# Batch-norm factors of a graph stack split in two, and the last stores moved to another queue

## The chip, the cores and the metric

The kernel runs on one core of one Trainium2 chip. The metric is the device time of one execution in microseconds; the median of three runs is compared. Engines are named as in the profile: PE (matrix products and transposes), DVE (vector), ACT (scalar), POOL (GpSimd), SP (issues DMAs only).

## What is computed

There are B = 16 graphs of N = 1024 nodes with H = 1024 features and E = 4 experts. A router picks one expert per graph. Each graph goes through two products, then a batch norm over all graphs of one expert, relu, a residual and a layer norm per node:

```python
scores = x.mean(axis=1) @ router_w + router_b
top1 = jnp.argmax(scores, axis=-1)
W = expert_w[top1]
support = jnp.einsum('bnh,bhk->bnk', x, W)
out = jnp.einsum('bnm,bmk->bnk', adj, support)
# s, ss, cnt: sums of out, of out*out, and counts, over the graphs of each expert
mean = s / cnt
var = ss / cnt - mean * mean
y = (out - m) * inv * bn_gamma[top1] + bn_beta[top1]   # m, inv: mean, 1/sqrt(var+eps) of the graph's expert
x = layernorm(x + relu(y))
```

## The kernel before, in words

**Products.** Each graph has two runs of seven steps (a product of 2 x 2 blocks in seven block products; `STEPS` = 7, `ALL` = 14). A step has two operand pairs u = 0, 1; `pair` (L404) issues 24 matmuls for one pair (operands split in a high and a low part). ACT makes the high parts (L530, L549), DVE the sums and the low parts (L723, L760, L763). The result is kept transposed: features on the partitions, C = 8 chunks of 128 features, nodes along the row. The batch norm's sums come from `accum_out` of the copies (`sums_of`). For the last graph (B - 1) they go to `last_sums` [P, 2, C, 2]: sum and sum of squares, chunk, and half j of the nodes. Chunks 0 to 3 (HC = 4) are the low half of the features, 4 to 7 the high half. The last block to be finished is chunks 0 to 3 of node half 1: four PSUM banks, copied by ACT one by one (L567, in `evacuate`) after `pairs_done`, each then squared on DVE (`square_last`, L936).

**Factors.** In the last graph's second run DVE does `experts_of_graphs` at step 8 and `totals_before` (L916 to L926) at step 10, between operand preparations: sums of the other 15 graphs by expert. After the last product follow, all on DVE with the power on POOL (L380, L382): `square_last`, `moments_of_last`, `moments_of_experts`, `factors_of_last`, and later `factors_of_graphs` (L969 to L978), which makes `scale` and `shift` for the 15 graphs. It stands between the two halves of unit 0. `then` (L891) makes DVE wait for its own last instruction. `bn_var` tells POOL to begin, `bn_inverse` tells DVE that it is done, `bn_ready` tells ACT.

**Output stage.** The outputs of the 15 other graphs wait in DRAM (`outT`). The stage has 32 units of 512 nodes. Unit 0 and 1 are the halves of the last graph and lie in slots 4 and 5, still in SBUF; units 2 to 31 take slots 0 to 5 in turn, five cycles of six (`CYCLES`). A unit needs two 1 MB loads of `outT` (L303) and two of x (L306), and ends in two 1 MB stores of y (L671). Its steps: relu with the factors on ACT (L646, `relu_piece`, or `relu_last` for units 0 and 1), 32 transposes on PE into four PSUM tiles (L484, `turn_unit`), add of x and statistics on DVE (L1007, L1010, L1015, L1019, L1020, `add_and_measure`, twice per unit), power and product on POOL (L388, L391), normalise on ACT (L667), DMA issue on ACT (L671). ACT goes relu of the next unit's half h, then normalise and store of this unit's half h. PE waits for `relu_done` (for unit 0 after 8 relus of 256 columns), for later units after both halves, and for `tile_added` of the PSUM tile that it reuses.

**SP's queue** holds all loads in program order. A slot's `outT` loads wait for `tile_turned` of the unit before it in the slot, its x loads for `y_stored` of that unit's halves. The first 20 loads are issued before or at the end of the last product. The last cycle's ACT code (L690 to L695) and the first two units' (L673 to L684) stand outside the loop.

## Time and profile before

| | us |
|---|---|
| median of 3 runs (lowest, highest) | 2929.17 (2929.05, 2929.22) |
| profiled execution, its own time | 2928.95 |
| its span, first to last instruction | 2927.2 |
| granted PE clock, mean of the span | 0.949 of full speed |
| busy: PE, DVE, ACT, POOL | 2639.8, 2517.5, 1668.2, 227.3 |
| DMA moved | 528.97 MB, mean 181 GB/s |

Busy time is read against the span: PE is busy for 90% of it. In forty slices of the span PE stands at 9 tenths until slice 34 and at 4 from then on, while the DMA row goes from 4 to 9 tenths. These are the products and the output stage. A row of the timeline gives start, length, engine, line and operation; in brackets stands how long the engine was idle before and what ended that. SPq and ACTq are DMA issues of SP and ACT.

### The profile page before, as it was taken

The page shows a single profiled execution, that of the slowest core. Times are in us where ns is not written, and L with a number is a line of the kernel's source. Part 1 is how long each engine was busy: PE and PEld are TensorE (multiplying, and loading weights), DVE is VectorE, ACT ScalarE, POOL GpSimd, SP SyncE. Part 2 cuts the span into 40 slices and gives each one's busy share as a digit, 9 for nine tenths or more (in the row PEclk, how much of TensorE's full clock was granted, in tenths as well). Part 3 has the DMA queues.
Part 4 walks back from the last instruction along what each step waited for, and adds up shares of the span by engine and source line. Part 5 has one row for each costly group of instructions (what it writes and reads, how often), then busy time and mean ns, then how long its engine had stood idle before and what let it go on. Part 6 is the DMA issues. An engine that isn't in the chain of part 4 may idle for free.

```text
span 2927.2 us, 37111 instructions
## 1 busy us (share of the span) xinstructions
PE 2639.8 (90%) x11843; PEld 2203.1 (75%) x11843; DVE 2517.5 (86%) x2808; ACT 1668.2 (57%) x1829; POOL 227.3 (8%) x282
## 2 busy tenths in 40 slices
PE   8999999999999999999999999999999997444443
PEld 7888888888888888888888888888888886333443
DVE  8988989898989898989898989898898985777776
ACT  4554555555555546554646464546455555777775
POOL 1101010101010000000000000010101001111111
PEclk9999999999999999999999999999999998666676
DMA  6645454555545454545454545454545437999997
GB/s 195 158 154 126 143 122 151 118 168 115 172 111 167 112 154 127 159 122 146 134 131 148 129 136 133 148 117 154 126 139 126 139 121 269 384 414 413 413 414 318
DMA packets 268749, 528.97 MB, mean 181 GB/s; under 512 B 15986, under 2 KB 77618, under 8 KB 268722
## 3 DMA queue, kind: packets, MB, share of 16 engines
q1 hardware_dynamic: 186402, 328.87, 34.9%
q0 software_dynamic: 32384, 67.12, 12.8%
q10 hardware_dynamic: 49936, 132.65, 11.7%
q8 instruction: 13, 0.21, 0.0%
q14 instruction: 14, 0.11, 0.0%
HBM read 398.56 MB, written 130.02 MB: 181 GB/s over the span
## 4 chain that ended last, share of the span: by engine, by line
PE 83%; SPq 9%; DVE 3%; ACT 2%; DMA 2%; issue 1%; POOL 0%; ACTq 0%; DVEq 0%; POOLq 0%
PE acc L411 82%; SPq L306 6%; SPq L303 3%; ACT x_piece L667 1%; DMA out<-outT_scratch 1%; DVE x_piece L1007 1%; DVE ln_stats L1010 1%; DMA l<-in_x 1%; ACT out L646 0%; ACT zT L646 0%; PE acc L484 0%; DMA out_y<-x_piece 0%; DVE l L723 0%; POOL ln_mean_etc L388 0%; DVE s_lo L760 0%
## 5 line engine op out<-in xcount | busy, mean ns | idle before, releaser
L411 PE MATMUL acc<-t_hi,s_hi 128*128 128x512 f32 x3584 | 1394.8, 389 | 0.6 <-DVE t_lo L763 0.6
L411 PE MATMUL acc<-t_hi,s_lo 128*128 128x512 f32 x3584 | 1394.2, 389 | 0.0
L411 PE MATMUL acc<-t_lo,s_hi 128*128 128x512 f32 x3584 | 1394.2, 389 | 0.0
L411 PEld LDWEIGHTS acc<-t_hi,s_hi 128*128 128x128 f32 x3584 | 672.7, 188 | 141.2 <-DVE t_lo L763 1.1
L411 PEld LDWEIGHTS acc<-t_hi,s_lo 128*128 128x128 f32 x3584 | 672.7, 188 | 139.9
L411 PEld LDWEIGHTS acc<-t_lo,s_hi 128*128 128x128 f32 x3584 | 672.7, 188 | 139.4
L760 DVE TENSOR_TENSOR s_lo<-l,s_hi 128x1024 fp32r<-128x1024 f32 x384 | 467.4, 1217 | 242.3 <-ACT s_hi L530 241.0
L530 ACT ACTIVATE s_hi<-l 128x1024 fp32r<-128x1024 f32 x384 | 404.5, 1053 | 334.2 <-PE acc L411 325.7
L549 ACT ACTIVATE t_hi<-zT 128x1024 fp32r<-128x1024 f32 x192 | 201.4, 1049 | 121.2 <-DVE zT L723 121.2
L707 DVE STREAM_TRANSPOSE adjT<-adj_raw 128x1024 f32<-128x1024 f32 x120 | 258.3, 2153 | 0.0
L549 ACT ACTIVATE t_hi<-adjT 128x1024 fp32r<-128x1024 f32 x192 | 201.8, 1051 | 86.3 <-DVE adjT L723 86.3
L763 DVE TENSOR_TENSOR t_lo<-zT,t_hi 128x1024 fp32r<-128x1024 f32 x192 | 234.4, 1221 | 0.0
L763 DVE TENSOR_TENSOR t_lo<-adjT,t_hi 128x1024 fp32r<-128x1024 f32 x192 | 234.1, 1219 | 0.0
L1007 DVE TENSOR_TENSOR x_piece<-x_piece,acc 128x1024 f32<-128x1024 f32 x128 | 154.9, 1210 | 90.3 <-PE acc L484 90.1
L573 ACT ACTIVATE zT<-acc 128x2048 f32<-128x2048 f32 x80 | 149.7, 1872 | 111.2 <-PE acc L411 111.2
L530 ACT ACTIVATE s_hi<-s_sum 128x1024 fp32r<-128x1024 f32 x64 | 68.0, 1063 | 251.4 <-DVE s_sum L723 251.4
L573 ACT ACTIVATE out<-acc 128x2048 f32<-128x2048 f32 x64 | 120.7, 1886 | 149.8 <-PE acc L411 149.8
L667 ACT ACTIVATE x_piece<-x_piece,ln_mean_etc 128x1024 f32<-128x1024 f32 x128 | 151.4, 1230 | 65.9 <-POOL ln_mean_etc L391 65.9
L1010 DVE BATCH_NORM_STATS2 ln_stats<-x_piece 128x6 f32<-128x512 f32 x256 | 164.7, 685 | 4.4
L356 POOL DMA_DIRECT2D out<-in_x x109 | 116.2, 1086 | 622.0 <-DMA out<-in_x 590.5
L484 PE MATMUL acc<-ident,out 128*128 128x128 f32 x384 | 71.4, 365 | 102.9 <-ACT out L646 102.9
L723 DVE TENSOR_TENSOR l<-l,l 128x1024 f32<-128x1024 f32 x128 | 149.9, 1212 | 0.0
(109 smaller groups left out, 1895.1 us busy)
## 6 DMA issues: line engine op xcount, KB each, us to landing
out<-in_x POOLq DMA_DIRECT2D x128, 512.0 KB, 5.6
l<-in_L_gnn_expert_w SPq DMA_DIRECT2D x64, 1024.0 KB, 5.1
x_piece<-in_x SPq DMA_DIRECT2D x64, 1024.0 KB, 20.4
out_y<-x_piece ACTq DMA_DIRECT2D x64, 1024.0 KB, 9.0
l<-in_x SPq DMA_DIRECT2D x63, 1024.0 KB, 6.1
adj_raw<-in_adj SPq DMA_DIRECT2D x480, 128.0 KB, 4.1
outT_scratch<-out ACTq DMA_DIRECT2D x60, 1024.0 KB, 5.4
zT<-outT_scratch SPq DMA_DIRECT2D x20, 1024.0 KB, 18.1
```

What stands on the lines that cost most here:

```text
L306: sp.dma_start(x_pieces[s][h][:], x_pairs[pair]).then_inc(x_in[s][h], 16)
L411: last = pe.matmul(acc[bank_set][:, i, :], st[q][:, t, rows], mv[q][:, t, :], start=(first and t == 0 and n == 0), stop=(close and t == 1 ...
L530: act.activation(s_hi[q][:], source, ACT.Copy).then_inc(hi_ready, 1)
L549: act.activation(t_hi[q][:], source, ACT.Copy).then_inc(hi_ready, 1)
L573: act.activation(quarter(dest, i2, j2), acc[(run + s) % 2][:], ACT.Copy).then_inc(act_evac, 1)
L667: last = act.activation(row, row, ACT.Identity, bias=ln_shift[s][:, 2 * h + t:2 * h + t + 1], scale=ln_scale[s][:, 2 * h + t:2 * h + t + 1])
L707: dve.transpose(adjT[:, :, c * P:(c + 1) * P].rearrange("p c (i r) -> p c i r", r=QUADRANT), raw[:].rearrange("p i (r c) -> p c i r", r=QU ...
L723: dve.tensor_tensor(dest, a, c, op).then_inc(combined, 1)
L760: dve.tensor_tensor(s_lo[q][:], source, s_hi[q][:].bitcast(F32), ALU.subtract).then_inc(lo_ready, 1)
L763: dve.tensor_tensor(t_lo[q][:], source, t_hi[q][:].bitcast(F32), ALU.subtract).then_inc(lo_ready, 1)
L1007: dve.tensor_tensor(row, row, tile_ps[t], ALU.add).then_inc(tile_added, 1)
L1010: last = dve.bn_stats(ln_stats[h][:, t % 2, half, :], row[:, half * BANK:(half + 1) * BANK])
```

## The change

It has three parts.

1. `totals_before` moves from step 10 to step 9 of the last run and also scales the totals; a new `factors_before` stands at step 10 and makes `scale` and `shift` of the 15 graphs for the experts from the other graphs' totals, with the totals of the last graph's own expert set to zero there. `factors_of_graphs`, `moments_of_experts` are gone; `factors_after` adds the last graph's factors to the graphs of its expert.
2. For the last graph's own factors the high chunks are finished before `square_last`, the low ones after it. PE signals the first three banks of its last pair (`last_banks`), and ACT copies bank by bank. ACT begins with the relu of unit 0's high chunks over all 512 columns, then the low ones in two halves; the relus of unit 2 move between unit 0's and unit 1's normalise.
3. In the last cycle of the output stage ACT only normalises; the twelve stores are issued by SP, after all its loads, each waiting for `y_ready`.

Cut where "..." stands. The functions `moments`, `moments_of_last`, `moments_of_experts`, the old `factors_of_last` and `factors_of_graphs` are removed.

```diff
-last_sums, last_total = small("last_sums", [P, 2, C, 2]), small("last_total", [P, 2, C])
-last_sq = small("last_sq", [P, C])
+last_sums = small("last_sums", [P, 2, C, 2])
+minus_sq = small("minus_sq", [P, E * C])
+
+of_last_expert, other_expert = small("of_last_expert", [P, B]), small("other_expert", [P, E])
...
+def store_rows(queue, pair, s, h):
+    queue.dma_start(y_pairs[pair], x_pieces[s][h][:]).then_inc(y_stored[s][h], 16)
...
+        i = CYCLES - 1
+        for s in range(SLOTS):
+            for h in range(2):
+                sp.wait_ge(y_ready, (i * SLOTS + 2 + s) * 2 + (h + 1))
+                store_rows(sp, i * 2 * SLOTS + 2 * s + h, s, h)
...
         pool.wait_ge(bn_var, 1)
-        pool.tensor_tensor(of_last[:, 1], of_last[:, 1], minus_half[:, 0], ALU.pow).then_inc(bn_inverse, 1)
-        pool.wait_ge(bn_var, 2)
         pool.tensor_tensor(var, var, minus_half[:], ALU.pow).then_inc(bn_inverse, 1)
+        for n, half in ((2, HIGH), (3, LOW)):
+            pool.wait_ge(bn_var, n)
+            pool.tensor_tensor(of_last[:, 1, half], of_last[:, 1, half], minus_half[:, 0, half],
+                               ALU.pow).then_inc(bn_inverse, 1)
...
+LOW, HIGH = slice(0, HC), slice(HC, C)
...
-        def pair(bank_set, step, u):
+        def pair(bank_set, step, u, banks=None):
...
+                    if banks is not None and t == 1 and i < HC - 1:
+                        last.then_inc(banks, 1)
             last.then_inc(pairs_done, 1)
...
-                    pair(bank_set, run * STEPS + s, u)
+                    ends = isinstance(b, int) and (b, run, s, u) == (B - 1, 1, STEPS - 1, 1)
+                    pair(bank_set, run * STEPS + s, u, last_banks if ends else None)
...
-            by_rows = isinstance(n, int) and n == 0
+            first = n if isinstance(n, int) else 2
...
-                    if by_rows and t % 2 == 0 and c == 0:
-                        pe.wait_ge(relu_done, t // 2 + 1)
-                    if not by_rows and t == 0 and c % HC == 0:
-                        pe.wait_ge(relu_done, n * 2 + (c // HC + 1))
+                    if first == 0 and t % 2 == 0 and c == 0:
+                        pe.wait_ge(relu_done, t // 2 + 2)
+                    if first == 1 and t == 0 and c == 0:
+                        pe.wait_ge(relu_done, 5)
+                    if first > 1 and t == 0 and c % HC == 0:
+                        pe.wait_ge(relu_done, n * 2 + (c // HC + 2))
...
-            act.wait_ge(pairs_done, pairs_after(b, j, 1))
+            by_bank = isinstance(b, int) and (b, j) == (B - 1, ALL - 1)
+            if not by_bank:
+                act.wait_ge(pairs_done, pairs_after(b, j, 1))
             if run and s == 6:
                 act.sem_inc(carried, 1)
                 for c in range(HC):
+                    if by_bank and c < HC - 1:
+                        act.wait_ge(last_banks, c + 1)
+                    elif by_bank:
+                        act.wait_ge(pairs_done, pairs_after(b, j, 1))
                     last = act.activation(out[:, c, HALF:N], acc[(run + s) % 2][:, c, :], ACT.Copy,
                                           accum_out=sums_of(b, c, 1))
                     if isinstance(b, int) and c < HC - 1:
...
-        def normalise_and_store(n, s, h, pair):
+        def normalise(n, s, h):
...
+
+        def normalise_and_store(n, s, h, pair):
+            normalise(n, s, h)
             act.wait_ge(y_ready, n * 2 + (h + 1))
-            act.dma_start(y_pairs[pair], x_pieces[s][h][:]).then_inc(y_stored[s][h], 16)
+            store_rows(act, pair, s, h)
 
         act.wait_ge(bn_ready, 1)
-        for h in range(2):
-            rows = slice(2 * h * P, 2 * (h + 1) * P)
-            relu_last(4, 0, rows)
-            relu_last(4, 1, rows).then_inc(relu_done, 1)
-        for h in range(2):
-            relu_last(5, h).then_inc(relu_done, 1)
-            normalise_and_store(0, 4, h, 4 * last + h)
+        relu_last(4, 1).then_inc(relu_done, 1)
         act.wait_ge(bn_ready, 2)
         for h in range(2):
-            relu_piece(0, 0, h)
+            relu_last(4, 0, slice(2 * h * P, 2 * (h + 1) * P)).then_inc(relu_done, 1)
+        for n in (1, 0):
+            relu_last(5, n).then_inc(relu_done, 1)
+        normalise_and_store(0, 4, 0, 4 * last)
+        act.wait_ge(bn_ready, 3)
+        relu_piece(0, 0, 0)
+        normalise_and_store(0, 4, 1, 4 * last + 1)
+        relu_piece(0, 0, 1)
+        for h in range(2):
             normalise_and_store(1, 5, h, 4 * last + 2 + h)
...
-                normalise_and_store(i * SLOTS + 2 + s, s, h, i * 2 * SLOTS + 2 * s + h)
+                normalise(i * SLOTS + 2 + s, s, h)
...
+            then(dve.tensor_scalar(of_last[:, 0:2], of_last[:, 0:2], last_count[:], None, ALU.mult))
+            of_graph = bn_scratch[:, 0:B * E].rearrange("p (b e) -> p b e", b=B)
+            then(dve.tensor_tensor(of_graph, is_expert[:].rearrange("p e b -> p b e"),
+                                   is_last.unsqueeze(1).to_broadcast([P, B, E]), ALU.mult))
+            then(dve.tensor_reduce(of_last_expert[:], of_graph, AX_X, ALU.add))
+            then(dve.tensor_scalar(other_expert[:], is_last, -1.0, 1.0, ALU.mult, ALU.add))
+
+            then(dve.tensor_tensor(totals, totals, count_of, ALU.mult))
+            variance(mean, var, minus_sq[:].rearrange("p (e c) -> p e c", e=E))
+
+        def variance(first, second, scratch):
+
+            then(dve.scalar_tensor_tensor(out=scratch, in0=first, scalar=-1.0, in1=first, op0=ALU.mult,
+                                          op1=ALU.mult))
+            dve.scalar_tensor_tensor(out=second, in0=scratch, scalar=BN_EPS, in1=second, op0=ALU.add,
+                                     op1=ALU.add).then_inc(bn_var, 1)
+
+        def factors_before():
+
+            products = bn_scratch[:].rearrange("p (b c e) -> p b c e", e=E, b=B)
+            expert_of = is_expert[:].rearrange("p e b -> p b e").unsqueeze(2).to_broadcast([P, B, C, E])
+            dve.wait_ge(bn_inverse, 1)
+            then(dve.tensor_tensor(var, var, gamma_beta[:, 0], ALU.mult))
+            then(dve.tensor_tensor(mean, mean, var, ALU.mult))
+            then(dve.tensor_tensor(mean, gamma_beta[:, 1], mean, ALU.subtract))
+            then(dve.tensor_tensor(totals, totals,
+                                   other_expert[:].unsqueeze(1).unsqueeze(3).to_broadcast([P, 2, E, C]), ALU.mult))
+            for table, own in ((var, scale), (mean, shift)):
+                then(dve.tensor_tensor(products, expert_of,
+                                       table.rearrange("p e c -> p c e").unsqueeze(1).to_broadcast([P, B, C, E]),
+                                       ALU.mult))
+                then(dve.tensor_reduce(own[:], products, AX_X, ALU.add))
+
+        def add_last(half, j):
+
+            then(dve.scalar_tensor_tensor(out=of_last[:, 0:2, half], in0=last_sums[:, :, half, j],
+                                          scalar=last_count[:], in1=of_last[:, 0:2, half], op0=ALU.mult,
+                                          op1=ALU.add))
+
+        def factors_of_last(n, half):
+            variance(of_last[:, 0, half], of_last[:, 1, half], minus_sq[:, 0:HC])
+            dve.wait_ge(bn_inverse, n)
+            then(dve.tensor_tensor(last_scale[:, half], of_last[:, 1, half], of_last[:, 2, half], ALU.mult))
+            then(dve.tensor_tensor(last_shift[:, half], of_last[:, 0, half], last_scale[:, half], ALU.mult))
+            then(dve.tensor_tensor(last_shift[:, half], of_last[:, 3, half], last_shift[:, half], ALU.subtract))
+            dve.sem_inc(bn_ready, 1)
+
+        def factors_after():
+
+            products = bn_scratch[:, 0:B * C].rearrange("p (b c) -> p b c", b=B)
+            for own, table in ((last_scale, scale), (last_shift, shift)):
+                then(dve.tensor_tensor(products, of_last_expert[:].unsqueeze(2).to_broadcast([P, B, C]),
+                                       own[:].unsqueeze(1).to_broadcast([P, B, C]), ALU.mult))
+                then(dve.tensor_tensor(table[:], table[:], products, ALU.add))
+            dve.sem_inc(bn_ready, 1)
...
-            dve.wait_ge(squared, (B - 1) * C + (LAST_SQUARES + 1))
...
+            if j == STEPS + 2:
+                totals_before()
             if j == STEPS + 3:
-                totals_before()
+                factors_before()
+        dve.wait_ge(squared, (B - 1) * C + (LAST_SQUARES + 1))
+        add_last(HIGH, 0)
+        add_last(HIGH, 1)
+        add_last(LOW, 0)
+        factors_of_last(2, HIGH)
         square_last()
-        moments_of_last()
-        moments_of_experts()
-        factors_of_last()
+        add_last(LOW, 1)
+        factors_of_last(3, LOW)
+        factors_after()
...
                 add_and_measure(n, 4 + n, h, 16)
-                if (n, h) == (0, 0):
-                    factors_of_graphs()
```

## Rows read from the trace of the kernel before

**Rows 1.** Windows after the last product; last three columns PEclk, DMA share, GB/s.
```profile
2468.00:2500.00 32.00, 13.19 (x73) 11.78 (x74) 25.47 (x47) 24.00 (x33) 5.23 (x9) 0.71 0.65 224
2500.00:2898.00 398.00, 173.02 (x921) 159.39 (x919) 307.17 (x571) 294.93 (x338) 50.20 (x113) 0.69 1.03 413
2898.00:2927.20 29.20, 5.94 (x32) 5.30 (x32) 15.84 (x30) 15.13 (x16) 3.39 (x8) 0.65 0.43 173
```

**Rows 2.** Chain that ended last, 2300 us on: start, length, what.
```profile
2407.85 44.05 PE acc L411 x193
2457.24 0.70 ACT out L567 x2
2461.95 1.68 POOL of_last L380
2464.31 4.05 ACT out L646 x8
2470.54 1.23 DVE x_piece L1007
```

**Rows 3.** Timeline of DVE around the last product: start, length, operation, [idle before].
```profile
2433.40 0.31 DVE L916 TENSOR_TENSOR sums<-sums 128x120 f32<-128x120 f32 x1
2438.81 1.23 DVE L760 TENSOR_TENSOR s_lo<-l,s_hi 128x1024 fp32r<-128x1024 f32 x1
2457.96 0.69 DVE L936 SCALAR_TENSOR_TENSOR last_junk<-out 128x512 bf16<-128x512 f32 x1 [9.09 <-ACT out L567]
2459.80 0.69 DVE L936 SCALAR_TENSOR_TENSOR last_junk<-out 128x512 bf16<-128x512 f32 x1
```

**Rows 4.** Timeline of DVE, units 0 to 2.
```profile
2476.14 0.18 DVE L969 TENSOR_TENSOR by_expert_of<-by_expert_of 128x32 f32<-128x32 f32 x1
2480.61 1.22 DVE L1007 TENSOR_TENSOR x_piece<-x_piece,acc 128x1024 f32<-128x1024 f32 x1 [0.23 <-DVE shift L978]
...
2500.11 1.22 DVE L1007 TENSOR_TENSOR x_piece<-x_piece,acc 128x1024 f32<-128x1024 f32 x1 [2.63 <-PE acc L484]
```

**Rows 5.** Timeline of ACT, units 0 to 3.
```profile
2487.38 2.37 ACT L667 ACTIVATE x_piece<-x_piece,ln_mean_etc 128x1024 f32<-128x1024 f32 x2 [3.66 <-POOL ln_mean_etc L391]
...
2498.81 2.36 ACT L667 ACTIVATE x_piece<-x_piece,ln_mean_etc 128x1024 f32<-128x1024 f32 x2
2502.00 2.93 ACT L646 ACTIVATE zT<-zT,shift,scale 128x512 f32<-128x512 f32 x4 [0.83 <-ACT x_piece L667]
```

**Rows 6.** Timeline of SP's queue, the outT loads of unit 7.
```profile
2494.22 1.01 SPq L303 DMA_DIRECT2D out<-outT_scratch  x2
```

**Rows 7.** Timeline of POOL.
```profile
2463.60 5.43 POOL L382 TENSOR_TENSOR by_expert_of<-by_expert_of,minus_half 128x32 f32<-128x32 f32 x1
2477.09 0.82 POOL L391 TENSOR_TENSOR ln_mean_etc<-ln_mean_etc 128x2 f32<-128x2 f32 x1
```

**Rows 8.** Stores of y (L671), all 64: the line on landing.
```profile
DMA to landing us min/median/max: 4.0/9.0/9.8
```

**Rows 9.** The outT loads of unit 27 (L303, 2808 to 2811 us): issue, landing.
```profile
L303 SPq DMA_DIRECT2D zT<-outT_scratch x2: 1027/2979/4931, 2808.5 to 2809.7; - x2
DMA to landing us min/median/max: 17.6/20.7/23.9
```

**Rows 10.** Timeline of ACT, the last six units.
```profile
2837.65 2.93 ACT L646 ACTIVATE zT<-zT,shift,scale 128x512 f32<-128x512 f32 x4 [0.82 <-ACT x_piece L667]
2850.60 0.39 ACTq L671 DMA_DIRECT2D out_y<-x_piece  x1
2859.11 2.93 ACT L646 ACTIVATE out_piece<-out_piece,shift,scale 128x512 f32<-128x512 f32 x4 [0.46 <-ACT x_piece L667]
2864.33 0.38 ACTq L671 DMA_DIRECT2D out_y<-x_piece  x1
...
2898.21 2.93 ACT L646 ACTIVATE out<-out,shift,scale 128x512 f32<-128x512 f32 x4 [5.10 <-DMA out<-outT_scratch]
...
2922.74 0.38 ACTq L671 DMA_DIRECT2D out_y<-x_piece  x1
```

More of the change, by code:

```diff
@@ L198, in graph_layer @@
         x_in, y_stored = ([[sem(f"{n}{s}_{h}") for h in range(2)] for s in range(SLOTS)] for n in ("x_in", "y_stored"))
-        last_copied = sem("last_copied")
+        last_banks, last_copied = sem("last_banks"), sem("last_copied")
         relu_done, tile_turned, tile_added, ln_taken, ln_aggregated, ln_var, ln_scaled, ln_ready, y_ready = (
@@ L938, in square_last @@
                     then(last)
-                    dve.wait_ge(squared, (B - 1) * C + (LAST_SQUARES + 1))
-                def moments(both, count, squares):
-                    then(count)
-                    then(dve.tensor_tensor(squares, both[:, 0], both[:, 0], ALU.mult))
-                    then(dve.tensor_tensor(both[:, 1], both[:, 1], squares, ALU.subtract))
-                    dve.tensor_scalar(both[:, 1], both[:, 1], BN_EPS, None, ALU.add).then_inc(bn_var, 1)
-                def moments_of_last():
-                    then(dve.tensor_tensor(last_total[:], last_sums[:, :, :, 0], last_sums[:, :, :, 1], ALU.add))
-                    then(dve.tensor_tensor(of_last[:, 0:2], of_last[:, 0:2], last_total[:], ALU.add))
-                    moments(of_last[:, 0:2], dve.tensor_scalar(of_last[:, 0:2], of_last[:, 0:2], last_count[:], None,
-                                                               ALU.mult), last_sq[:])
@@ L954, in moments_of_experts @@
-                def moments_of_experts():
-                    products = bn_scratch[:, 0:2 * E * C].rearrange("p (m e c) -> p m e c", m=2, e=E)
-                    then(dve.tensor_tensor(products, last_total[:].unsqueeze(2).to_broadcast([P, 2, E, C]),
-                                           is_last.unsqueeze(1).unsqueeze(3).to_broadcast([P, 2, E, C]), ALU.mult))
-                    then(dve.tensor_tensor(totals, totals, products, ALU.add))
-                    moments(totals, dve.tensor_tensor(totals, totals, count_of, ALU.mult), products[:, 0])
@@ L961, in factors_of_last @@
-                def factors_of_last():
-                    dve.wait_ge(bn_inverse, 1)
-                    then(dve.tensor_tensor(last_scale[:], of_last[:, 1], of_last[:, 2], ALU.mult))
-                    then(dve.tensor_tensor(last_shift[:], of_last[:, 0], last_scale[:], ALU.mult))
-                    dve.tensor_tensor(last_shift[:], of_last[:, 3], last_shift[:], ALU.subtract).then_inc(bn_ready, 1)
-                def factors_of_graphs():
-                    dve.wait_ge(bn_inverse, 2)
-                    then(dve.tensor_tensor(var, var, gamma_beta[:, 0], ALU.mult))
-                    then(dve.tensor_tensor(mean, mean, var, ALU.mult))
-                    then(dve.tensor_tensor(mean, gamma_beta[:, 1], mean, ALU.subtract))
-                    products = bn_scratch[:].rearrange("p (b c e) -> p b c e", e=E, b=B)
-                    expert_of = is_expert[:].rearrange("p e b -> p b e").unsqueeze(2).to_broadcast([P, B, C, E])
-                    for table, own in ((var, scale), (mean, shift)):
-                        then(dve.tensor_tensor(products, expert_of,
-                                               table.rearrange("p e c -> p c e").unsqueeze(1).to_broadcast([P, B, C, E]),
-                                               ALU.mult))
-                        then(dve.tensor_reduce(own[:], products, AX_X, ALU.add))
-                    dve.sem_inc(bn_ready, 1)
```

## The prediction

> **What bounds the kernel now.** The windows come first. The product stage is set by PE: the chain runs there through 193 matmuls in 44.05 us, 0.228 us each, without a gap [rows 2]. Behind it lies a second stage of 32 units, and its windows show three parts: 32 us in which the DMA engines move only 224 GB/s, 398 us at 413 GB/s, and 29.2 us at 173 GB/s [rows 1]. Only the middle looks DMA-bound, so I asked the timelines who waits for whom. In nearly all of it ACT waits for no transfer. One loop sets the pace: relu on ACT, transposes on PE, add and statistics on DVE, power on POOL, normalise on ACT, next relu. It turns in 13.73 us where the code is unrolled (stores at 2850.60 and 2864.33 [rows 10]). One unit moves 4 MB in and 2 MB out, 6.29e6 bytes, which is 15.2 us at 413 GB/s. So the loads fall behind by over 1 us a unit, six slots of prefetch hide that for some 25 units, and only the last units wait: the relu at 2898.21 stood 5.10 us for its load [rows 10]. Two clocks run, then, a compute chain and a DMA stream, and each part of the change must be priced on both. The chain now starts late: between the last matmul (the copies start at 2457.24) and DVE's first add (2470.54) lie 13.3 us of small work [rows 2].
>
> **Step 1, factors of half the features during the product.** The last square on DVE starts at 2459.80 [rows 3] because four copies of 0.6 us follow the last matmul. With copies bank by bank only the fourth still starts at 2457.24, takes 0.70 [rows 2], and the last square starts where now the first one does, at 2457.96 [rows 3]. From the last square's start to POOL's start it is 2.15 us now (2459.80 to 2461.95 [rows 2, 3]); three of six small operations behind the square, 0.21 each, are gone: 1.5, so POOL starts at 2459.5. POOL took 1.68 us for 8 elements per partition and 5.43 for 32 [rows 2, 7], 0.157 per element, so 4 elements take about 1.05. From POOL's end to ACT's first relu it is 0.68 now (2461.95 + 1.68 to 2464.31 [rows 2]); one more semaphore step makes 0.8. First dependent relu: 2461.3 instead of 2464.31, 3.0 us. It takes 4 relus instead of 8 in front of the first transposes, half of 4.05 us [rows 2]: 2.0 more. DVE's first add comes at 2465.5, **5.0 us** earlier.
>
> What this rests on: the factors of the other half need some nine small operations and a power, 3.3 us. DVE sat idle for 9.09 us before 2457.96 [rows 3], that is from 2448.9; ACT's last four squares of about 0.76 follow, to 2452, and the factors are there by 2455.4, in time for ACT at 2457.95. The relu of that half, 4 x 0.73 us (as the 2.93 of [rows 5]), ends at 2460.9, just ahead of 2461.3; were it late, the excess counts in full, bound 0 to 0.5. The four operations behind the last factors (about 1.3 us) end at 2462.6, before PE can begin at 2463.5.
>
> **Step 2, factors of the other experts during the product.** Now they stand on DVE between the two halves of unit 0, from 2476.14 to 2480.61, 4.47 us [rows 4]. Without them the second half starts one pitch after the first; the pitch is 5.60 (2470.54 to 2476.14 [rows 2, 4]). Unit 0, second half: 2471.1 instead of 2480.61, **9.5 us** earlier, and unit 1 the same. The cost goes under the product. The totals now take from 2433.40 to 2438.81 [rows 3], 5.4 us; they move one step up with about 1.4 us more; in their old place stand the factors, about 4.5 us, behind a POOL power of 5.43 [rows 7]. If all of that (9.9 us) fell on the next operand, made at 2438.81 to 2441.2 [rows 3], it would be ready at 2451.1 less the 5.4 us that left that place: 2445.7. PE needs it for its last 24 matmuls, 24 x 0.228 before 2457.1, at 2451.7. The moved totals, 6.8 us long, meet DVE where it waits for ACT's operand copies; if no idle time took them up, the operand would come at 2452.5. Cost zero, cover 6 us; bound 0 to 0.8.
>
> A row on POOL bears on this: its 0.2 us product took 0.82 at 2477.09 [rows 7], ending with a DVE operation on two SBUF tiles, while the 5.43 us power ran beside such DVE operations at 2463.60 and slowed none visibly. The Trainium skill (SBUF — State Buffer, section SBUF: two separate sides) says that such a DVE operation and a GpSimd one hold their shared ports exclusively; by that rule the moved power could wait for DVE's subtractions, some 5 us more. By the sum above the operand would then come at 2450.7, still 1 us early: the rule would use up the cover and no more.
>
> **Step 3, the order of ACT's work at units 1 to 3.** Normalise follows the start of a DVE half by 6.77 (2480.61 to 2487.38 [rows 4, 5]). The relus of unit 2 now go ahead of unit 1's normalise, so DVE goes from unit 1 into unit 2 without the wait of 2.63 [rows 4]. Starts on DVE: 2465.5, 2471.1, 2476.7, 2482.3, then unit 2 at 2487.9 (now 2500.11). Unit 1's last normalise: 2482.3 + 6.77 = 2489.1 (now 2498.81). Unit 3's first relu follows it by 3.19 as now [rows 5]: 2492.3, ending 2495.2. Unit 2's first normalise then starts at 2495.2 (DVE would allow 2494.7); now it is 2500.11 + 6.77 = 2506.88. From here on the loop is the old one, **11.7 us** earlier.
>
> **Step 4, what the DMA stream gains.** Of the 32 us at 224 GB/s, 32 - 32 x 224/413 = 14.6 were idle [rows 1]. The queues are full for good from the outT loads of unit 7 at 2494.22 [rows 6], which stand behind a load that waits for unit 0's second store. That store comes at 2478.8 + 2.4 = 2481.2 (its relu of unit 2 goes first) instead of 2489.8 (2487.38 + 2.4 [rows 5]). The same transfers lie before the point, so the stream gains 8.6 us, bounds 5.0 (what its first request gains) and 11.7. In bytes: 8.6 x 413 = 3550 KB, of which the stores, 150 GB/s and 11.7 us ahead, have 1755; the loads have 1795 at 263 GB/s, **6.8 us ahead**. So the loads lose 4.9 us against the chain. Unit 27's outT load lands at 2809.7 + 23.9 = 2833.6 [rows 9] and is wanted at 2837.65 [rows 10]: 4.05 us of slack become -0.9. A relu late by up to 1.9 us costs nothing, since ACT waits about that long for POOL behind it (6.77 less the relu, product and DMA issue between). Cost of this step: 0, bound 0 to 4.
>
> **Step 5, stores of the last six units behind the last loads.** SP's stores wait in line behind every load; nothing is queued behind them but one another. From the store of unit 26 on (2844.9 - 11.7, about 2834 with the last ACT store landed) all 413 GB/s go to loads. A load piece then takes 2.54 us where it took about 3.9, so the waits of the last units go. They cost now 2850.60 to 2922.74, 72.14 us, less 5 x 13.73: **3.5 us** [rows 10]. ACT also issues no stores there; the gap of 0.46 in front of the relu at 2859.11 [rows 10] closes (with an overlap of 0.1), five times about 0.52: **2.6 us**. Do the held stores clear in time? Loads left at 2834 are those left at 2841 now: 59 us x 413 GB/s to 2900 less eight stores, 16 MB or 39 us, done at 2873. Ten stores at 2.54 are out by 2898.4, and unit 31's first is ready at 2917.2 - 17.7 = 2899.5. One microsecond of margin; then the last store, as now, ends the run 4.5 us after its issue at 2922.74 [rows 10]. SP reacts to a semaphore where ACT ran on: 0.1 lost.
>
> **Sum.** 11.7 + 3.5 + 2.6 - 0.1 = 17.7 us. Span 2927.2 to 2909.5. The profiled execution took 2928.95, 0.22 below the median of 2929.17; taken from the median: **2911.5 us**.
>
> **Rivals.** (A) The loads come late. If the stream gains only its first request's 5.0 us, the loads are (2065 - 1755)/263 = 1.2 us ahead, 10.5 behind the chain; unit 27 waits 4.05 - 10.5 + 1.9 = 4.5 us and the end goes to 2916. For it: many small idle stretches at the start that I moved as a block. Against: each request is released by an event that moves 5 to 12 us.
> (B) The held stores drain slowly. No row shows stores following each other without loads; alone one takes 4.0 us to land, beside loads 9.0 [rows 8]. At 3.5 us each, twelve from 2873 end at 2915 + 1.5, or 2918 for the median; the point is 3.0 us per store. At 4.0, the row's bound, 2921 + 1.5, or 2924.
> (C, slower) The same mechanism further: above 5.0 us per store (210 GB/s, when HBM takes writes from one queue at half the rate of the mixed stream) the end passes 2933 and by over 0.2% the old time. Against: in the middle two queues together run at 413 [rows 1].
> (D) The end hangs on total bytes. Then only the stream's 8.6 us count: 2920.6. The last 29.2 us at 173 GB/s [rows 1] speak against it. The Trainium skill (DMA: Bandwidth & Descriptors, section Issuing engines are not separate DMA queues) says that DMAs run on the same 16 engines whichever engine issues them; by that rule the move of the stores buys no bandwidth, only order, and if the bytes were the limit it would bring nothing.
> (E) The change at the start doesn't do what it says, because the half's relu or the factors in front delay ACT and PE: with no idle time for the totals and the power held up by 5 us, PE waits 5.8 us in the product: 2917.3; with the half's relu behind the factors too, 2.9 more, 2920.2.
>
> **How the numbers follow.** Forecast 0.62 (2909 to 2914), A 0.17, B 0.09, D 0.05, E 0.04, C 0.03. The range leaves out C, D, half of E and the far end of B: 2908.5 to 2918.5; its lower end allows 3 us for a power or a relu gap cheaper than taken. This kernel's measurement can tell about 0.2%, 5.9 us, from no change. Slower is C, 0.03; within 0.2% the upper end of B and what D and E may add to each other, 0.04; faster 0.93.
>
> **What would show it.** Right: DVE's first add near 2465.5, no gap of 4.47 behind unit 0's first half, unit 2 on DVE near 2488, no outT wait of ACT above 2 us in the last six units, relu directly behind normalise there, DMA at 413 GB/s until about 2898. Wrong: outT waits at units 25 to 28 (A); the last store landing over 5 us after its normalise (B, C); ACT idle between the last copy and the relus for more than 0.5 us (E).

## The result, and the profile after

| | before | after |
|---|---|---|
| median, us (lowest, highest) | 2929.19 (2929.05, 2929.89), 4 runs | 2911.34 (2911.08, 2911.76), 4 runs |
| profiled execution, its span | 2928.95, 2927.2 | 2911.76, 2910.0 |
| ratio after to before | | 0.9938, 95% interval 0.9926 to 0.995 |

The changed kernel is 17.85 us faster by the medians. The two profiled executions lie 17.2 us apart; the last matmul of the product starts 0.4 us later in the second, so the work behind it is 17.6 us shorter:

```profile
2457.14 0.39 PE L424 MATMUL acc<-t_hi,s_lo 128*128 128x512 f32 x1
```

```profile
2456.74 0.39 PE L411 MATMUL acc<-t_hi,s_lo 128*128 128x512 f32 x1
```

The first row is after the change, the second before. All of the gain lies behind the product. In what follows the lines are those of the changed kernel: L1057 is the add of x (L1007 before), L670 the relu (L646), L691 the normalise (L667), L247 the store (L671), L309 the outT load (L303).

The windows of the stage, as in [rows 1], last columns PEclk, DMA share and GB/s; the first stretch begins at 2440 us so that it takes in the end of the product in both:

```profile
2440.00:2500.00 60.00, 35.10 (x178) 30.08 (x176) 47.24 (x106) 42.98 (x69) 6.89 (x13) 0.79 0.91 342
2500.00:2840.00 340.00, 148.46 (x783) 137.15 (x784) 260.86 (x483) 255.48 (x292) 43.23 (x98) 0.68 1.03 413
2895.00:2910.00 15.00, 0.55 (x4) 0.31 (x2) 6.55 (x16) 4.74 (x4) 1.78 (x4) 0.61 0.54 217
```

The same stretch of the kernel before:

```profile
2440.00:2500.00 60.00, 30.32 (x149) 25.64 (x148) 36.98 (x88) 35.90 (x64) 11.28 (x10) 0.78 0.79 286
```

From 2440 to 2500 us the engines move 342 GB/s instead of 286: 56 x 60 = 3360 KB more, 8.1 us of a full stream. The middle stays at 413 GB/s, as before.

The DVE timeline, to be laid beside [rows 2 to 4]:

```profile
2441.33 1.22 DVE L789 TENSOR_TENSOR s_lo<-l,s_hi 128x1024 fp32r<-128x1024 f32 x1
...
2458.29 0.69 DVE L1020 SCALAR_TENSOR_TENSOR last_junk<-out 128x512 bf16<-128x512 f32 x1
...
2465.68 1.22 DVE L1057 TENSOR_TENSOR x_piece<-x_piece,acc 128x1024 f32<-128x1024 f32 x1 [2.94 <-PE acc L502]
...
2471.28 1.22 DVE L1057 TENSOR_TENSOR x_piece<-x_piece,acc 128x1024 f32<-128x1024 f32 x1
...
2488.24 1.22 DVE L1057 TENSOR_TENSOR x_piece<-x_piece,acc 128x1024 f32<-128x1024 f32 x1
```

The last square starts at 2458.29 (2459.80 before) and follows its own copy at once, because the copies now come one by one while PE works, 0.68 us apart. The first add of x stands at 2465.68 instead of 2470.54, the second half of unit 0 at 2471.28 instead of 2480.61, unit 2 at 2488.24 instead of 2500.11. ACT, beside [rows 5]:

```profile
2457.57 0.60 ACT L591 ACTIVATE out<-acc 128x512 f32<-128x512 f32 x1
2458.06 0.19 ACT L591 ACTIVATION_READ_ACCUMULATOR out<-acc 128x1 f32 x1
2458.15 2.91 ACT L670 ACTIVATE out<-out,last_shift,last_scale 128x512 f32<-128x512 f32 x4
2461.41 9.68 ACT L670 ACTIVATE out<-out,last_shift,last_scale 128x256 f32<-128x256 f32 x16 [0.34 <-DVEq L1001]
...
2472.46 2.37 ACT L691 ACTIVATE x_piece<-x_piece,ln_mean_etc 128x1024 f32<-128x1024 f32 x2 [1.36 <-POOL ln_mean_etc L404]
...
2489.23 2.37 ACT L691 ACTIVATE x_piece<-x_piece,ln_mean_etc 128x1024 f32<-128x1024 f32 x2 [2.98 <-POOL ln_mean_etc L404]
...
2495.27 2.36 ACT L691 ACTIVATE x_piece<-x_piece,ln_mean_etc 128x1024 f32<-128x1024 f32 x2
```

The relu of the high chunks starts 0.09 us after the last copy's read of its sum has started (the second row) and ends at 2461.06; the factors of the low half release the next relu at 2461.41, so ACT idles 0.34 us. Unit 1's last normalise stands at 2489.23 (2498.81 before), unit 2's first at 2495.27 (2506.88 before): the chain enters the loop 11.6 us earlier. POOL, beside [rows 7]:

```profile
2430.24 6.31 POOL L391 TENSOR_TENSOR by_expert_of<-by_expert_of,minus_half 128x32 f32<-128x32 f32 x1 [152.40 <-DVE by_expert_of L970]
2453.56 1.02 POOL L394 TENSOR_TENSOR of_last<-of_last,minus_half 128x4 f32<-128x4 f32 x1 [17.01 <-DVE of_last L970]
2459.72 1.01 POOL L394 TENSOR_TENSOR of_last<-of_last,minus_half 128x4 f32<-128x4 f32 x1 [5.15 <-DVE of_last L970]
...
2472.23 0.19 POOL L404 TENSOR_TENSOR ln_mean_etc<-ln_mean_etc 128x2 f32<-128x2 f32 x1
```

And ACT in the last six units, beside [rows 10]:

```profile
2827.82 2.93 ACT L670 ACTIVATE zT<-zT,shift,scale 128x512 f32<-128x512 f32 x4 [1.96 <-DMA zT<-outT_scratch]
2831.58 2.37 ACT L691 ACTIVATE x_piece<-x_piece,ln_mean_etc 128x1024 f32<-128x1024 f32 x2 [0.82 <-POOL ln_mean_etc L404]
...
2841.15 2.93 ACT L670 ACTIVATE out_piece<-out_piece,shift,scale 128x512 f32<-128x512 f32 x4 [1.62 <-DMA out_piece<-outT_scratch]
2844.81 2.37 ACT L691 ACTIVATE x_piece<-x_piece,ln_mean_etc 128x1024 f32<-128x1024 f32 x2 [0.74 <-POOL ln_mean_etc L404]
...
2857.98 2.37 ACT L691 ACTIVATE x_piece<-x_piece,ln_mean_etc 128x1024 f32<-128x1024 f32 x2 [2.38 <-POOL ln_mean_etc L404]
2860.26 2.91 ACT L670 ACTIVATE out_piece<-out_piece,shift,scale 128x512 f32<-128x512 f32 x4
...
2871.14 2.37 ACT L691 ACTIVATE x_piece<-x_piece,ln_mean_etc 128x1024 f32<-128x1024 f32 x2 [2.38 <-POOL ln_mean_etc L404]
...
2884.31 2.37 ACT L691 ACTIVATE x_piece<-x_piece,ln_mean_etc 128x1024 f32<-128x1024 f32 x2 [2.38 <-POOL ln_mean_etc L404]
...
2903.18 2.37 ACT L691 ACTIVATE x_piece<-x_piece,ln_mean_etc 128x1024 f32<-128x1024 f32 x2 [3.22 <-POOL ln_mean_etc L404]
```

ACT still waits for an outT load twice, 1.96 us at unit 27's first relu and 1.62 at unit 28's. Behind the first, the normalise still waits 0.82 us for POOL, behind the second 0.74, so neither wait costs anything, by a margin of 0.7 to 0.8 us. From unit 28 to unit 30 ACT's first normalises stand 13.16 and 13.17 us apart (13.73 before); the relu at 2860.26 starts 0.09 us before the normalise ahead of it has ended, where a gap of 0.46 was. No wait for a load is left there. The last store leaves behind the normalise of 2903.18 and lands at about 2909.6.

### The profile page after: what moved, and what is told of

The parts are those of the page before. It is cut to its first block, busy times and chain, and to the rows that moved or that the text cites. A ratio compares the mean times of both kernels' runs of the same rounds, so it can differ in the third digit from the quotient of the medians.

```text
span 2910.0 us, 37120 instructions
## 1 busy us (share of the span) xinstructions
PE 2643.0 (91%) x11843; PEld 2207.5 (76%) x11843; DVE 2521.6 (87%) x2819; ACT 1667.1 (57%) x1825; POOL 227.7 (8%) x283
## 4 chain that ended last, share of the span: by engine, by line
PE 85%; DVE 6%; ACT 5%; issue 2%; POOL 1%; ACTq 1%; DMA 0%; DVEq 0%; SPq 0%; POOLq 0%
PE acc L424 84%; DVE x_piece L1057 3%; ACT x_piece L691 2%; DVE ln_stats L1060 2%; PE acc L502 1%; ACT out L670 1%; ACT out_piece L670 1%; ACT zT L670 1%; POOL ln_mean_etc L401 1%; DMA adj_first<-in_adj 0%; ACTq L247 0%; DVE ln_mv L1065 0%; POOL ln_mean_etc L404 0%; DVE ln_mean_etc L1070 0%; PE acc L468 0%
## 5 line engine op out<-in xcount | busy, mean ns | idle before, releaser
L1057 DVE TENSOR_TENSOR x_piece<-x_piece,acc 128x1024 f32<-128x1024 f32 x128 | 155.0, 1211 | 77.3 <-PE acc L502 77.3
L691 ACT ACTIVATE x_piece<-x_piece,ln_mean_etc 128x1024 f32<-128x1024 f32 x128 | 151.4, 1230 | 69.1 <-POOL ln_mean_etc L404 69.1
```

What stands on the lines that cost most here:

```text
L691: last = act.activation(row, row, ACT.Identity, bias=ln_shift[s][:, 2 * h + t:2 * h + t + 1], scale=ln_scale[s][:, 2 * h + t:2 * h + t + 1])
L1057: dve.tensor_tensor(row, row, tile_ps[t], ALU.add).then_inc(tile_added, 1)
```

## The experiments

Each kernel was timed beside the kernel before. Four medians of the kernel before, on different occasions, differ by up to some 0.2 us. From one profiled execution to the next the end of the product moved by up to 1.3 us: in the changed kernel and its variants the last matmul starts between 2456.55 and 2457.83. So differences under 1 us between variants are not read, and where two traces are compared closely, the start of the last matmul is taken off. The 95% intervals of the ratios reach 3 to 5 us to either side, more than most differences between the variants. Those differences rest on their single runs, none of which falls into the changed kernel's range of 2911.08 to 2911.76, and on what the traces show. Below, the head is parts 1 and 2 of the change, up to the loop of the output stage, and the tail is part 3.

### The head alone: the last stores on ACT again

```diff
-                i = CYCLES - 1
-                for s in range(SLOTS):
-                    for h in range(2):
-                        sp.wait_ge(y_ready, (i * SLOTS + 2 + s) * 2 + (h + 1))
-                        store_rows(sp, i * 2 * SLOTS + 2 * s + h, s, h)
...
-                        normalise(i * SLOTS + 2 + s, s, h)
+                        normalise_and_store(i * SLOTS + 2 + s, s, h, i * 2 * SLOTS + 2 * s + h)
```

> The changed kernel with the twelve stores of the last six units issued by ACT again, as before; all that comes before the output stage's last cycle is the changed one. Theory of two clocks (compute chain 11.7 us ahead, loads only some 6 to 8.6 us ahead, the end goes by the later one): the relu of unit 31 waits for its outT load until about 2890 to 2892, and the time is 2920.6 to 2923. Rival, one path on which every part brings its own gain: the start keeps its full 11.7 us, 2917.5, with no wait for outT longer than before (5.1 us).

Measured: 2920.01 us (ratio to before 0.9969, interval 0.9957 to 0.998). ACT's relus of units 28 to 31 in its timeline:

```profile
2843.43 2.93 ACT L665 ACTIVATE out_piece<-out_piece,shift,scale 128x512 f32<-128x512 f32 x4 [3.83 <-DMA out_piece<-outT_scratch]
...
2858.50 2.93 ACT L665 ACTIVATE out_piece<-out_piece,shift,scale 128x512 f32<-128x512 f32 x4 [4.22 <-DMA out_piece<-outT_scratch]
...
2874.45 2.93 ACT L665 ACTIVATE out<-out,shift,scale 128x512 f32<-128x512 f32 x4 [5.11 <-DMA out<-outT_scratch]
...
2889.20 2.93 ACT L665 ACTIVATE out<-out,shift,scale 128x512 f32<-128x512 f32 x4 [3.91 <-DMA out<-outT_scratch]
```

The first relu of each of these units stands 3.8 to 5.1 us for its load. The head is 11.6 us ahead, the time gained is 9.2. The single path falls, 2917.5 is 2.5 us away. The end came 0.6 us earlier than the range that I gave, and unit 31's relu 0.8 us earlier (2889.20). At unit 27 this trace's relu starts on its load at 2826.78, 6.8 us before that load landed in the kernel before (2833.6); at unit 31 it is 9.0 us (2889.20 against 2898.21), which is the gain in time. So the loads gain on the old ones while the chain waits. That they do because its stores then come later and take less from them is my reading; no run isolates it.

### The tail alone: the kernel before with its last stores on SP

The same five lines added to SP of the kernel before, and ACT's last cycle without the issues.

> The kernel before with the third part of the change alone: the last twelve stores issued by SP behind its loads. Theory of two clocks: the waits for the last outT loads go (3.5 us) and ACT issues no stores on the loop's path (2.6 us), 2923.1; unit to unit 13.2 us in the last cycle. Rival: the order of transfers is worth nothing because the bytes are the same, only ACT's time counts: 2926.6, with the wait of about 5 us for unit 31's outT load still there.

Measured: 2923.23 us, 6.0 less (ratio 0.998, interval 0.9971 to 0.999). ACT in the last cycle:

```profile
2881.96 2.37 ACT L675 ACTIVATE x_piece<-x_piece,ln_mean_etc 128x1024 f32<-128x1024 f32 x2 [2.38 <-POOL ln_mean_etc L399]
...
2889.82 2.92 ACT L654 ACTIVATE out<-out,shift,scale 128x512 f32<-128x512 f32 x4
2895.13 2.37 ACT L675 ACTIVATE x_piece<-x_piece,ln_mean_etc 128x1024 f32<-128x1024 f32 x2 [2.38 <-POOL ln_mean_etc L399]
```

First normalises 13.17 us apart, the relus on their heels, and the trace has no wait of ACT for an outT load from 2800 us on. The rival, order without worth, falls: it asked for 2926.6 and a wait of 5 us.

The two together would be 9.2 + 6.0 = 15.2 us if they added up. The change gives 17.85. The missing 2.7 us are close to what the loads hold back in the first of these runs (11.6 less 9.0 at unit 31, 2.6) and no longer do when the stores stand behind them.

### Only three units held

```diff
-                for s in range(SLOTS):
+                for s in range(3):
                     for h in range(2):
                         sp.wait_ge(y_ready, (i * SLOTS + 2 + s) * 2 + (h + 1))
```

ACT issues the stores where s is 3 or more.

> The changed kernel, but SP holds back only the six stores of units 26 to 28; ACT issues the six of units 29 to 31 itself. Theory: the loads are all issued by about 2865, so holding the first three units' stores does nearly all for the loads; what is lost is ACT's issue time on the loop for units 29 and 30, 2 x 0.52 us: 2912.4. Rival: the whole gain of the move is ACT's issue time, then holding is not needed and half of 2.6 us is lost: 2912.6 too, but with the waits for outT loads of units 29 to 31 as without the hold (over 2 us each). The traces tell them apart, the times do not.

Measured: 2912.46 us, 1.1 above the changed kernel. The waits for outT are the same two as there (1.75 and 1.58 us, both absorbed) and none follows. So the first six held stores do all for the loads, and two gaps on ACT cost 1.1 us, 0.55 each. Five such gaps are 2.8 us, as are five units at 13.17 instead of 13.73 us; of the tail's 6 us some 3.2 are then order, against 3.5 in the forecast.

### Copies not bank by bank

```diff
-                    by_bank = isinstance(b, int) and (b, j) == (B - 1, ALL - 1)
+                    by_bank = False
```

> The changed kernel with ACT's four copies after the whole last product instead of bank by bank. Theory: the last copy starts 1.7 us later (2459.3 instead of 2457.6), the relu of the high chunks ends at 2462.9, the low factors come at 2463.1, and the chain is 1.7 us later to the end: 2913.1. Rival: hidden by the relu of the high chunks or by loads, 2911.4.

Measured: 2913.34 us, 2.0 above the changed kernel; between the profiled spans it is 1.5. From the start of the last matmul to the first relu of the low chunks (2456.75 to 2462.93) it takes 6.2 us here and 4.3 (2457.14 to 2461.41) in the changed kernel: 1.9 on the path. Nothing hides it.

### The high half's relu held back

```diff
-                act.wait_ge(bn_ready, 1)
-                relu_last(4, 1).then_inc(relu_done, 1)
-                act.wait_ge(bn_ready, 2)
+                act.wait_ge(bn_ready, 2)
+                relu_last(4, 1).then_inc(relu_done, 1)
```

> The changed kernel, but ACT's relu of unit 0's high chunks waits for the factors of both halves, so it no longer runs beside the making of the low ones. Theory: the first dependent relu of the low chunks comes 2.9 us later and the whole chain with it: 2914.2; so most of what the split in halves gives is ACT's early relu. Rival: DVE and PE have slack behind it, 2911.4 to 2912.

```profile
2461.58 12.50 ACT L670 ACTIVATE out<-out,last_shift,last_scale 128x512 f32<-128x512 f32 x20 [3.16 <-DVEq L1000]
2475.44 2.37 ACT L691 ACTIVATE x_piece<-x_piece,ln_mean_etc 128x1024 f32<-128x1024 f32 x2 [1.36 <-POOL ln_mean_etc L404]
```

ACT is idle for 3.16 us, and the first normalise stands at 2475.44 instead of 2472.46. Measured: 2915.02 us, 3.7 above the changed kernel (3.0 between the spans, 2.8 with the last matmul's start taken off). The 2.9 us are confirmed. The 0.7 more in the medians is the scatter of single runs: the profiled execution here was the shortest of its four (2914.68), that of the changed kernel the longest (2911.76).

### The other experts' factors where they stood

`factors_before` and `factors_after` are called on DVE after the first half of unit 0, not in and behind the product:

```diff
-                    if j == STEPS + 3:
-                        factors_before()
...
-                factors_after()
...
                         add_and_measure(n, 4 + n, h, 16)
+                        if (n, h) == (0, 0):
+                            factors_before()
+                            factors_after()
```

> The changed kernel with the factors of the other experts (and the four operations that add the last graph's) made on DVE between the two halves of unit 0, where they stood before. Theory: DVE is behind from there on by their length, 4.7 + 1.3 = 6.0 us, and the whole chain with it: 2917.3. Rival: the chain is some 5 us ahead of the loads, so a delay at the start is taken up by the waits for loads later: 2911.4 to 2913.

```profile
2471.97 0.18 DVE L978 TENSOR_TENSOR by_expert_of<-by_expert_of 128x32 f32<-128x32 f32 x1
...
2478.07 1.22 DVE L1054 TENSOR_TENSOR x_piece<-x_piece,acc 128x1024 f32<-128x1024 f32 x1 [0.23 <-DVE shift L1009]
```

Measured: 2917.30 us, 5.96 above the changed kernel. 6.1 us lie between the two halves (2471.97 to 2478.07), and nearly all of it arrives at the end: 6.0 by the medians, 5.4 by the last normalise (2909.28 against 2903.18), with the 0.7 us taken off by which this product ended later. The rival, that a delay at the start is taken up by waits for loads later, falls: the two waits of the changed kernel cost nothing, so there was nothing to take up.

### ACT's old order at units 1 and 2

```diff
                 normalise_and_store(0, 4, 0, 4 * last)
-                act.wait_ge(bn_ready, 3)
-                relu_piece(0, 0, 0)
                 normalise_and_store(0, 4, 1, 4 * last + 1)
-                relu_piece(0, 0, 1)
+                act.wait_ge(bn_ready, 3)
                 for h in range(2):
+                    relu_piece(0, 0, h)
                     normalise_and_store(1, 5, h, 4 * last + 2 + h)
```

> The changed kernel with ACT's old order at units 1 and 2: unit 0's second normalise ahead of unit 2's first relu, and unit 2's second relu behind unit 1's first normalise. Theory: unit 2 starts on DVE at about 2490.7 instead of 2488.2, unit 2's first normalise at 2497.5 instead of 2495.3, end 2.2 us later: 2913.5. Rival: taken up by the waits for loads, 2911.4.

```profile
2466.24 1.22 DVE L1056 TENSOR_TENSOR x_piece<-x_piece,acc 128x1024 f32<-128x1024 f32 x1 [2.94 <-PE acc L502]
...
2491.33 1.22 DVE L1056 TENSOR_TENSOR x_piece<-x_piece,acc 128x1024 f32<-128x1024 f32 x1 [2.64 <-PE acc L502]
```

Unit 2 stands 25.1 us behind unit 0 on DVE, 22.6 in the changed kernel (2465.68 to 2488.24): 2.5 us. Measured: 2914.25 us, 2.9 above it, of which the later product took 0.5 in the trace. The rival, that the waits for loads take it up, falls here too.

### ACT's order turned round in the last cycle, and in all

With the chain as the bound, the next step is to break its loop: both relus of the next unit first, then both normalises.

```diff
                 for s in range(SLOTS):
-                    for h in range(2):
-                        if s + 1 < SLOTS:
-                            relu_piece(i, s + 1, h)
-                        normalise(i * SLOTS + 2 + s, s, h)
+                    if s + 1 < SLOTS:
+                        for h in range(2):
+                            relu_piece(i, s + 1, h)
+                    for h in range(2):
+                        normalise(i * SLOTS + 2 + s, s, h)
```

> The changed kernel with ACT's order in the last cycle turned round: both relus of the next unit, then both normalises of this one. Theory: the loop over ACT, DVE and POOL is broken, units follow at DVE's 11.2 us instead of 13.2, the compute would end 10 us earlier, but then the bytes set the end: in the changed kernel 217 GB/s in the last 15 us leave 7 us idle, so 2904 to 2906. Rival: the compute chain alone sets the end, 2901 to 2902. Second rival: the relus now wait for loads of units 29 and 30, which are not there earlier, and the gain is under 2 us: 2910.

Measured: 2909.30 us (ratio to before 0.9931, interval 0.9914 to 0.9947), 2.0 below the changed kernel and the fastest of all. The chain does come 9.3 us earlier (the last normalise starts at 2893.85, not 2903.18), but the time doesn't follow, and my own figure was 3 us too low. The first rival (2901 to 2902) falls. The second named a time close to the measured one (2910), but not its cause: ACT's waits for loads in the last cycle are 1.74, 1.55 and 0.31 us, and the chain ends 9.3 us early all the same. The windows of its last microseconds:

```profile
2901.00:2903.00 2.00, 0.00 (x0) 0.00 (x0) 0.00 (x0) 0.00 (x0) 0.00 (x0) 0.50 0.69 283
2903.00:2905.00 2.00, 0.00 (x0) 0.00 (x0) 0.00 (x0) 0.00 (x0) 0.00 (x0) 0.50 0.13 53
2905.00:2907.00 2.00, 0.00 (x0) 0.00 (x0) 0.00 (x0) 0.00 (x0) 0.00 (x0) 0.50 0.06 25
```

The full rate ends within 2901 to 2903, about where the sum of bytes put it. Behind it 53 and then 25 GB/s go on until 2907; 413/16 is 26, so the last 2 us move what one of the 16 DMA engines moves, at a DMA share of 0.06, one sixteenth. The last store, issued at 2896.2, lands at 2907.3. That a store completes only with the last engine's share is inferred from this; the trace doesn't name the engine.

> The same turned order in all cycles. Theory: in the middle the DMA stream is full at 413 GB/s, so a faster chain there only waits for loads; the time is that of the run with the last cycle alone, 2904 to 2907. Rival: a faster chain turns its slots over earlier and fills the idle time that is left at the start (298 GB/s between 2480 and 2490), up to 3 us more: 2902.

Measured: 2909.88 us, as the last cycle alone, and above the 2904 to 2907 that both were given. The rival (2902) falls. In the middle the faster chain only waits. Its waits for outT loads there, grouped, with the sum in us, the count and the longest:

```profile
ACT out_piece L670 <- DMA out_piece<-outT_scratch: 16.9, 3, 8.5
ACT zT L670 <- DMA zT<-outT_scratch: 16.8, 4, 7.3
ACT out L670 <- DMA out<-outT_scratch: 16.4, 3, 8.5
```

Ten waits, 50.1 us together, in the 315 us from 2500 to 2815, in which the changed kernel had none.

### Fewer stores on the deep queue

The turned order, with SP holding three units or two and ACT issuing the rest.

> The run with ACT's order turned in the last cycle, but SP holds only units 26 to 28 and ACT issues the stores of 29 to 31. In the turned run the mean rate ended at 2902.5 and the last store landed at 2907.3, with the rate of one of 16 engines (25 GB/s) in the last 2 us. Theory that one deep queue lets single DMA engines fall behind: with two queues the rest is shorter, 2906 to 2907.5. Rival, the uneven engines come from the bytes and not from the queue: 2909 to 2910.

> The same with only units 26 and 27 held. Theory of uneven queues: as with three, 2906 to 2908. Rival, the bytes set the end: 2909 to 2910. Third: loads of units 30 and 31 now share with more stores and ACT waits for them over 1 us, above 2910.

Measured: 2909.86 and 2909.53 us, both as the turned kernel within the noise. With three units held, the windows of the end look alike, on two queues:

```profile
2903.00:2905.00 2.00, 0.00 (x0) 0.00 (x0) 0.00 (x0) 0.00 (x0) 0.00 (x0) 0.50 0.18 74
2905.00:2907.00 2.00, 0.00 (x0) 0.00 (x0) 0.00 (x0) 0.00 (x0) 0.00 (x0) 0.50 0.06 27
```

My theory of the one deep queue falls; the uneven end stays when half of the stores come from the other queue. With two held, ACT ends later (last normalise 2900.25) and its last store lands 4.7 us after its issue at 2902.65, so the end is the chain's again. The third case, above 2910 us, did not come, though one relu waited 6.69 us for a load. Why the engines end so unevenly is open.

## Why the prediction was right

2911.5 was forecast, 2911.34 measured, with the mechanism that carried the sum: 17.7 us by the sum, 17.6 behind the product in the traces. By its steps:

**Step 1** said 5.0 us at DVE's first add: 2465.5 against 2465.68, 4.9 us. The product ended 0.4 us later in this execution, so the work behind it is 5.3 shorter. POOL took 1.02 and 1.01 us for 4 elements, 1.05 was worked out. The run without the bank copies shows 1.9 to 2.0 us for them; the run with the held relu 2.8 to 3.7 for the other half of the idea.

**Step 2** said 9.5 at unit 0's second half (9.3 measured) and no cost in the product. The operand came at 2441.33 + 2.4 = 2443.7, not 2445.7 as I took, with PE's need at about 2452: 8 us of cover were left. That this cost nothing in the product is shown only to within the scatter: in the ten traces with these factors in the product the last matmul starts at 2457.0 in the mean (2456.55 to 2457.69), in the two with the old head at 2456.74. The power took 6.31 us beside DVE's subtractions instead of 5.43, so it lost 0.9, not 5. This is the place where the Trainium skill (SBUF — State Buffer, section SBUF: two separate sides) says that one of the two blocks fully. This trace doesn't show that for the length of the power: it starts at 2430.24, inside the DVE subtraction of 2430.00 to 2431.22, and the three subtractions behind that one take 1.21 to 1.28 us (1.22 to 1.23 before). The 0.9 us is close to what the first subtraction still had to run (0.98), so the power may have been held just until its end; the alignment and the 6.3 us are the same in all eleven traces that have the power there, and none tells a hold from a slowing. The small POOL product, 0.82 us beside DVE's two-tile operation before, took 0.19 beside an operation that reads PSUM (2472.23), which agrees with the page. With the factors put back between the halves the same product again meets a two-tile operation (2472.91 to 2473.99) and takes 1.14 us. The factors put back cost 5.96 us.

**Step 3** said 11.7 us at unit 2's first normalise: 11.6 measured. The order was worth 2.2 by the sum, 2.5 to 2.9 by the run. I had ACT and DVE within 0.5 us of each other there.

**Step 4** said 8.6 us for the stream, 6.8 for the loads. The windows give 8.1, and unit 27's load landed at 2827.7, 5.9 us earlier. The wait at unit 27, forecast at 0.9, was 1.96, and there was one more at unit 28 that I had at zero. Both stayed under the slack behind POOL, so the term of zero was right, with 0.7 to 0.8 us to spare and not 1.0. By this, one more microsecond lost by the loads would have moved the end, and with so thin a margin the term of zero owes something to luck.

**Step 5** said 3.5 us for waits, 2.6 for ACT's issues, 0.1 lost: 6.0. The run with this part alone gave 6.0, by the gaps some 3.2 for waits and 2.8 for issues. Loads were all issued at 2865.5, where SP's first store stands, as this timeline row of SP (a merged group of twelve) and the line on landing show:

```profile
2865.55 40.40 SPq L247 DMA_DIRECT2D out_y<-x_piece  x12
```

```profile
DMA to landing us min/median/max: 4.0/16.8/18.8
```

Did the held stores clear in time? The sum had the tenth out at 2898.4 and one microsecond of margin before unit 31's first store. That store is ready at 2900.0, and the rate has fallen by then, but the tenth, unit 30's second, has not landed. Its issue and landing, and the window of its end:

```profile
L247 SPq DMA_DIRECT2D out_y<-x_piece x1: 372/372/372, 2892.3 to 2892.3; - x1
DMA to landing us min/median/max: 10.6/10.6/10.6
```

```profile
2898.00:2900.00 2.00, 0.00 (x0) 0.00 (x0) 2.00 (x3) 1.96 (x2) 0.00 (x0) 0.65 0.13 51
```

It lands at 2902.9, and unit 31's first store takes 5.4 us and lands at 2905.4, 0.2 us before the last store is issued at 2905.6, which then takes the 4.0 us of a store alone. So the working by bytes over mean rate was wrong by 4.5 us for the tenth store, and that this cost nothing is luck: the last store is issued 5.6 us behind the one that the margin was reckoned for. The rule of the same 16 engines (the Trainium skill, DMA: Bandwidth & Descriptors, section Issuing engines are not separate DMA queues) holds here, since the bytes and the middle rate are what they were; what moved was the order, and with it the waits.

**The rivals.** A, late loads, was seen in full only where the stores went back to ACT; in the change the loads were 1 us worse than forecast and it did not bite. B, slow drain: held stores with no load beside them moved at 420 GB/s, 2.5 us each and not 3, so it had no ground. C with it. D, the bytes as the bound, is wrong for the change, but something near it comes next: 9 us less of chain brought 2.0, and the end was then set by the DMA queue. E fell with steps 1 and 2.

What the sum did not foresee, though it didn't depend on it, is how little stands behind the chain: the floor that I put at 2904 to 2906 by the mean rate lies at 2909.3 to 2909.9 in the three turned runs that the queue ends, 1.5 to 2 us below the changed kernel.

## What to carry to other kernels

Where a compute loop and a transfer stream run side by side at nearly the same pace, work out how far each part of a change moves either one: here the head alone gave 9.2 us and the tail alone 6.0, but 17.85 together, because the head moves the chain past the loads and the tail moves the loads. Late stores whose buffers nobody reuses belong behind the last loads. And before shortening a chain further, take the end of the DMA queue from a trace and not from bytes by mean rate.

## What the runs showed of the hardware that was not expected

A queue that drains here does not stop all at once. In the turned kernel the rate fell from 420 to 53 and 25 GB/s over 5 us, with the rate of one sixteenth at the end; mean rate alone put the last landing 3 us too early. The changed kernel shows the same before unit 31's stores: 25 GB/s from 2899 to 2900.5, and the tenth held store landing at 2902.9.

The mixed stream, pure loads and pure stores do not run at one rate. The windows of the turned kernel, with loads alone and then stores (the last load lands at 2877.3; from 2880 to 2900 the figure is 421 as well):

```profile
2835.00:2865.00 30.00, 14.61 (x85) 13.25 (x83) 27.85 (x56) 25.90 (x31) 4.72 (x11) 0.80 1.04 399
2872.00:2900.00 28.00, 8.64 (x44) 7.90 (x42) 19.69 (x39) 16.72 (x18) 3.56 (x8) 0.62 1.03 421
```

399 GB/s for loads, 421 for stores, 413 for the mix. I had used 413 for all three.
